# Row maxima turned by TensorE and picked back with 64-row matmuls; weighted values on four 32-column tiles, inverse sums spread by four copies

## The diff under test

- `maxima` writes the negated maxima of a sequence into columns 0 and 64 (b even) or 1 and 65 (b odd) of a zeroed tile `neg_wide`, 66 columns wide, for each of two query tiles. `turn_maxima` turns them with two matmuls per visit into rows of a bank of `score_t`, and ScalarE copies the rows out (`maxima_out`) to `max_rows`. This is done in the visit before the one that uses them.
- `shift` now adds them with one matmul per head of 64 rows x 512 columns, the stationary operand being `pick`, a 0/1 pattern. `shift_whole` is gone, and both shifts of a visit stand ahead of the projections.
- `sum_keys` and `weigh` put the two query tiles and two halves of the head dimension on 32-column tiles, so that a partition of 64 of the inverses serves both heads: 4 copies of 64 partitions for 8 of 32. The rows of `wo` are loaded in that order, by 4 copies where 1 was.
- The first and the last visits of each attention have an order of their own; GpSimd makes `pick` and zeroes two tiles at the start.

```diff
@@ -99,7 +99,9 @@
 v_pair = sb("v_pair", [P, tiles, P])
 ident_r = sb("ident_r", [P, P], F32R)
 ones = sb("ones", [P, 32])
-neg_max = sb("neg_max", [P, batches, 2 * seq_tiles], F32R)
+pick = sb("pick", [P, 2, P], F32R)
+neg_wide = sb("neg_wide", [P, seq_tiles, head_dim + 2], F32R)
+max_rows = sb("max_rows", [P, seq], F32R)
 probs_t = sb("probs_t", [P, batches, 2, seq_tiles, seq])
 key_sum = sb("key_sum", [P, batches, 2, seq])
 inv_rows = sb("inv_rows", [P, 2, 2 * P])
@@ -145,7 +147,8 @@
 qk_hi_out, qk_lo_out = sem("qk_hi_out"), sem("qk_lo_out")
 scored, maxed = sem("scored"), sem("maxed")
 shifted, exped, key_summed = sem("shifted"), sem("exped"), sem("key_summed")
-keys_scored = sem("keys_scored")
+rows_turned, rows_out = sem("rows_turned"), sem("rows_out")
+rows_ready = sem("rows_ready")
 sum_made, pv_made, inverted = sem("sum_made"), sem("pv_made"), sem("inverted")
 inv_spread = [sem("inv_spread0"), sem("inv_spread1")]
 heads_out_done, heads_scaled = sem("heads_out_done"), sem("heads_scaled")
@@ -255,8 +258,12 @@
         n = att_n(L, kind)
         at = slice(part * pairs // 2, (part + 1) * pairs // 2)
         sp.wait_ge(wo_used, n * halves + 1)
-        sp.dma_start(wo_sb[:, at, :], wo[n].rearrange("(i p) n -> p i n", p=P)[:, at, :]
-                     ).then_inc(wo_loaded, 16)
+        wo_rows = wo[n].rearrange("(i p) n -> p i n", p=P)
+        for hh in range(2):
+            for dims in range(2):
+                there, here = 64 * dims + 32 * hh, 64 * hh + 32 * dims
+                sp.dma_start(wo_sb[there:there + 32, at, :], wo_rows[here:here + 32, at, :]
+                             ).then_inc(wo_loaded, 16)
     def load_w_up(L, part):
         at = slice(part * hidden, (part + 1) * hidden)
@@ -289,12 +296,11 @@
         v = visit_n(n, c)
         sp.wait_ge(inverted, v + 1)
         sp.wait_ge(heads_scaled, max(v, 1))
-        for hh in range(2):
-            for k in range(seq_tiles):
-                for copy in range(2):
-                    there, here = 64 * hh + 32 * copy, 64 * hh + 32 * k
-                    sp.dma_start(inv_wide[there:there + 32, c, k, :], inv_rows[here:here + 32, c, :]
-                                 ).then_inc(inv_spread[c], 16)
+        for k in range(seq_tiles):
+            for dims in range(2):
+                there, here = 64 * dims, 64 * k
+                sp.dma_start(inv_wide[there:there + 64, c, k, :], inv_rows[here:here + 64, c, :]
+                             ).then_inc(inv_spread[c], 16)
     def copy_half(n, i, c):
         sp.wait_ge(pv_made, visit_n(n, c) if i > 0 else visit_n(n, 0) + 1)
@@ -350,8 +356,13 @@
     pool.affine_select(out=ident[:], in_=ident[:], compare_op=ALU.not_equal, fill=1.0, base=0,
                        pattern=[[-1, P]], channel_multiplier=1).then_inc(ident_ready, 1)
     pool.memset(ones[:], 1.0)
+    pool.memset(neg_wide[:].bitcast(F32), 0.0).then_inc(rows_ready, 1)
+    pool.memset(max_rows[:].bitcast(F32), 0.0).then_inc(rows_ready, 1)
     pool.wait_ge(ident_ready, 1)
     pool.tensor_copy(ident_r[:], ident[:]).then_inc(ident_ready, 1)
+    for r in range(2):
+        rows_of = [ident[:, 64 * hh + r:64 * hh + r + 1].broadcast_to([P, P]) for hh in range(2)]
+        pool.tensor_tensor(pick[:, r, :], rows_of[0], rows_of[1], ALU.add).then_inc(rows_ready, 1)
     pool.dma_start(rows_all[:], rows.rearrange("a n -> (a n)").partition_broadcast(P)
                    ).then_inc(rows_loaded, 16)
...
@@ -559,36 +570,22 @@
                                          start=(kt == 0 and part == 0), stop=False, skip_group_check=True)
         return m
-    def shift(n, b, rows_of_first):
-
-        if rows_of_first == 0:
-            pe.wait_ge(maxed, step_n(n, b) + 1)
-        else:
-            pe.wait_ge(keys_scored, visit_n(n, b // 2) + 1)
-        half_q = P // 2
+    def turn_maxima(n, c, to_bank):
+
+        pe.wait_ge(maxed, step_n(n, 2 * c + 2))
+        to = score_t_bank[to_bank]
         for s in range(seq_tiles):
-            for hh in range(2):
-                rows = rows_of_first ^ hh
-                at = slice(rows * half_q, (rows + 1) * half_q)
-                to = score_t_of(b, hh).rearrange("p (k s q) -> p k s q", s=seq_tiles, q=P)
-                j = hh * seq_tiles + s
-                m = nc.tensor.matmul(to[:, :, s, at], neg_max[at, b, j:j + 1].broadcast_to([half_q, P]),
-                                     ident_r[at, None, at].broadcast_to([half_q, seq_tiles, half_q]),
-                                     start=False, stop=(rows_of_first == 1 and s == seq_tiles - 1),
-                                     skip_group_check=True)
-        m.then_inc((keys_scored, shifted)[rows_of_first], 1)
-
-    def shift_whole(n, b):
-
-        pe.wait_ge(maxed, step_n(n, b) + 1)
+            m = nc.tensor.matmul(to[0:head_dim + 2, s * P:(s + 1) * P],
+                                 neg_wide[:, s, :], ident_r[:], start=True, stop=True, skip_group_check=True)
+        m.then_inc(rows_turned, 1)
+
+    def shift(n, b):
+
         for hh in range(2):
             to = score_t_of(b, hh).rearrange("p (k q) -> p k q", q=seq)
-            for s in range(seq_tiles):
-                j = hh * seq_tiles + s
-                m = nc.tensor.matmul(to[:, :, s * P:(s + 1) * P],
-                                     neg_max[:, b, j:j + 1].broadcast_to([P, P]),
-                                     ident_r[:, None, :].broadcast_to([P, seq_tiles, P]),
-                                     start=False, stop=(s == seq_tiles - 1), skip_group_check=True)
+            rows = max_rows[heads_of(hh), None, :].broadcast_to([head_dim, seq_tiles, seq])
+            m = nc.tensor.matmul(to, pick[heads_of(hh), b % 2, :], rows,
+                                 start=False, stop=True, skip_group_check=True)
         m.then_inc(shifted, 1)
     def sum_keys(n, c):
@@ -596,7 +593,7 @@
         pe.wait_ge(key_summed, step_n(n, 2 * c + 2))
         for r in range(2):
             for j in range(4):
-                hh, s = j // seq_tiles, j % seq_tiles
+                s, hh = j // 2, j % 2
                 m = nc.tensor.matmul(score_t_bank[0][32 * j:32 * (j + 1), r * P:(r + 1) * P], ones[:],
                                      key_sum[:, 2 * c + r, hh, s * P:(s + 1) * P],
                                      start=True, stop=True, skip_group_check=True)
@@ -608,9 +605,11 @@
         for r in range(2):
             b = 2 * c + r
             for kt in range(seq_tiles):
-                for hh in range(2):
-                    m = nc.tensor.matmul(pv_bank[heads_of(hh), r * seq:(r + 1) * seq],
-                                         v_pair[:, b * seq_tiles + kt, heads_of(hh)],
+                for j in range(4):
+                    dims, hh = j // 2, j % 2
+                    at = 64 * hh + 32 * dims
+                    m = nc.tensor.matmul(pv_bank[32 * j:32 * (j + 1), r * seq:(r + 1) * seq],
+                                         v_pair[:, b * seq_tiles + kt, at:at + 32],
                                          probs_t[:, b, hh, kt, :],
                                          start=(r == 0 and kt == 0), stop=(kt == seq_tiles - 1),
                                          skip_group_check=True)
@@ -618,26 +617,35 @@
     def score_visit(n, c, after, values=None):
-        late = values is not None and c == 1
-        if after is not None and not late:
+        opening, late = values is not None and c == 0, values is not None and c == 1
+        closing = after is None
+        if not (closing or opening or late):
             score_rows(*after)
-        if values is None or c == 1:
+        if not opening:
             pe.wait_ge(exped, step_n(n, 2 * c))
         if values is None:
             pe.wait_ge(inverted, visit_n(n, c) - 1)
+        if not (opening or closing):
+            pe.wait_ge(rows_out, visit_n(n, c) + 1)
         pe.wait_ge(qk_lo_out, proj_n(n, 2 * c + 2))
-        for r in range(2):
-            if values is not None and c == 0:
-                for hh in range(2):
-                    pe.wait_ge(*v_out_by(values, v_chunks - 4 + 2 * r + hh))
-            score_keys(n, 2 * c + r)
-            if r == 0:
-                shift(n, 2 * c, 0)
-                if late:
-                    score_rows(*after)
+        if opening:
+            for j in (v_chunks - 4, v_chunks - 3):
+                pe.wait_ge(*v_out_by(values, j))
+        score_keys(n, 2 * c)
+        if opening:
+            for j in (v_chunks - 2, v_chunks - 1):
+                pe.wait_ge(*v_out_by(values, j))
+            turn_maxima(n, c, 2)
+            score_rows(*after)
+        if opening or closing:
+            pe.wait_ge(rows_out, visit_n(n, c) + 1)
+        shift(n, 2 * c)
+        if late:
+            score_rows(*after)
+        score_keys(n, 2 * c + 1)
+        shift(n, 2 * c + 1)
         if after is not None:
             score_rows(after[0], after[1] + 1)
-        shift(n, 2 * c, 1)
     def project_visit(kind, n, c, first):
@@ -660,7 +668,8 @@
```

(28 more changed lines are left out.)

## The computation

```python
def _attention(x, cond, wq, wk, wv, wo, bo):
    B, Sq, _ = x.shape
    Sk = cond.shape[1]
    q = (x @ wq).reshape(B, Sq, N_HEADS, D_HEAD)
    k = (cond @ wk).reshape(B, Sk, N_HEADS, D_HEAD)
    v = (cond @ wv).reshape(B, Sk, N_HEADS, D_HEAD)
    scale = D_HEAD ** (-0.5)
    attn = jnp.einsum('bqhd,bkhd->bhqk', q, k) * scale
    attn = jax.nn.softmax(attn, axis=-1)
    out = jnp.einsum('bhqk,bkhd->bqhd', attn, v).reshape(B, Sq, N_HEADS * D_HEAD)
    return out @ wo + bo
h = _layernorm(x, g1, b1)
x = _attention(h, h, wq1, wk1, wv1, wo1, bo1) + x
h = _layernorm(x, g2, b2)
x = _attention(h, cond, wq2, wk2, wv2, wo2, bo2) + x
h = _layernorm(x, g3, b3)
proj = h @ w_ff1 + b_ff1
a, gate = jnp.split(proj, 2, axis=-1)
ff = a * jax.nn.gelu(gate, approximate=False) @ w_ff2 + b_ff2
return ff + x
```

## The kernel as it stood

| | |
|---|---|
| median of 3 runs | 659.55 us (659.06 to 663.83) |
| the profiled execution | 660.65 us, its span 658.7 us |
| TensorE (PE) busy | 616.6 us, 94% |
| its weight loads (PEld) busy | 493.7 us, 75% |
| VectorE, ScalarE, GpSimd busy | 435.8, 294.0, 331.8 us |
| mean granted TensorE clock | 0.986 |
| chain that ended last | PE 80%, SyncE's queue (SPq) 7%, issue 5%, DVE 4% |
| of it SPq L296, the spread of the inverses | 6% |
| a steady visit, from one `weigh` to the next (L612, 72.07 to 79.09) | 7.02 us |
| L575, `shift`, x512 | 43.1 us busy |
| L588, `shift_whole`, x256 | 41.0 us busy |
| L612, `weigh`, x1024 | 128.2 us busy, weight loads 69.4 us |
| L600, `sum_keys`, x1024, 128*32 tiles | 41.2 us busy, weight loads 24.1 us |
| L673, `project_out`: TensorE idle before it, for `heads_t` L420 | 11.3 us |
| L600: TensorE idle before it, for ScalarE's `probs_t` L866 | 4.0 us |
| the last `weigh` of the first attention, in the chain at 153.97 | 2.78 us |
| copies `inv_wide<-inv_rows` | 512, 1.8 us from issue to landing |

### Profiler output for the unedited kernel

How to read it: one execution, slowest core, us unless ns; L and a number is a source line. 1 busy time by engine, 2 the same in 40 slices (tenths; PEclk the granted TensorE clock), 3 DMA queues, 4 the chain that set the end, 5 groups by cost and what they waited for, 6 DMA issues and landing times.

```text
span 658.7 us, 17059 instructions
## 1 busy us (share of the span) xinstructions
PE 616.6 (94%) x6237; PEld 493.7 (75%) x6237; DVE 435.8 (66%) x654; ACT 294.0 (45%) x417; POOL 331.8 (50%) x401
## 2 busy tenths in 40 slices
PE   4989999998989999997989999999798999999897
PEld 3777777777777787776767777877686787777787
DVE  6567777733867777733757777777267777777273
ACT  2645455430645445431445455454135455454132
POOL 4236656763256656763121556666522756666320
PEclk9999999998999999998979999999999999999999
DMA  5003433330003422340001133323301132222201
GB/s 176 16 26 90 121 103 87 106 103 24 16 23 89 125 78 71 100 121 22 1 3 33 35 104 101 116 80 97 102 7 33 34 104 72 82 72 73 72 6 33
DMA packets 70873, 45.43 MB, mean 69 GB/s; under 512 B 11120, under 2 KB 67440, under 8 KB 70832
## 3 DMA queue, kind: packets, MB, share of 16 engines
q1 hardware_dynamic: 69568, 44.08, 23.6%
q0 software_dynamic: 80, 0.39, 0.2%
q10 hardware_dynamic: 1184, 0.41, 0.2%
HBM read 10.76 MB, written 0.52 MB: 17 GB/s over the span
## 4 chain that ended last, share of the span: by engine, by line
PE 80%; SPq 7%; issue 5%; DVE 4%; ACT 2%; POOL 1%; DMA 1%; POOLq 0%; DVEq 0%; ACTq 0%
PE pv L612 16%; PE score_t L557 13%; PE score L542 6%; PE pv L473 6%; PE score_t L473 6%; SPq L296 6%; PE score L673 5%; PE score_t L600 5%; PE proj L473 4%; PE score_t L588 4%; PE score_t L575 3%; PE score_t L478 3%; PE pv L478 2%; PE proj L478 2%; PE score L473 1%
## 5 line engine op out<-in xcount | busy, mean ns | idle before, releaser
L410 POOL TENSOR_TENSOR key_sum<-probs_t 128x512 f32<-128x512 f32 x128 | 164.1, 1284 | 157.3 <-ACT probs_t L866 156.6
L1054 DVE TENSOR_REDUCE neg_max<-score 128x4 fp32r<-128x1024 f32 x128 | 156.0, 1218 | 46.4 <-PE score L542 46.3
L866 ACT ACTIVATE probs_t<-score_t 128x1024 f32<-128x1024 f32 x128 | 130.0, 1022 | 120.5 <-PE score_t L575 120.5
L1062 DVE RECIPROCAL inv_rows<-score_t 128x256 f32<-128x256 f32 x64 | 112.5, 1757 | 61.6 <-PE score_t L600 61.6
L612 PE MATMUL pv<-probs_t,v_pair 128*64 128x256 f32 x1024 | 128.2, 394 | 0.2 <-DMA v_pair<-v_sb 0.2
L872 ACT ACTIVATE heads_t<-pv 128x512 f32 (+1 forms) x64 | 38.3, 598 | 152.2 <-PE pv L612 152.2
L420 POOL TENSOR_TENSOR heads_t<-heads_t,inv_wide 128x512 f32 (+1 forms) x64 | 82.2, 1284 | 43.5 <-issue 25.7
L612 PEld LDWEIGHTS pv<-probs_t,v_pair 128*64 128x64 f32 x1024 | 69.4, 140 | 42.2 <-issue 14.4
L557 PE MATMUL score_t<-q_hi,k_lo 64*128 64x256 f32 x512 | 76.6, 293 | 4.7 <-ACT probs_t L866 4.5
L673 PE MATMUL score<-wo_sb,heads_t 128*128 128x128 f32 x512 | 63.4, 282 | 11.3 <-POOL heads_t L420 11.3
L557 PE MATMUL score_t<-q_lo,k_hi 64*128 64x256 f32 x512 | 73.0, 279 | 0.0
(11 more groups left out here) (106 smaller groups left out, 948.7 us busy)
## 6 DMA issues: line engine op xcount, KB each, us to landing
v_pair<-v_sb SPq DMA_DIRECT2D x64, 256.0 KB, 2.7
inv_wide<-inv_rows SPq DMA_DIRECT2D x512, 32.0 KB, 1.8
wq_raw<-in_wq_dram SPq DMA_DIRECT2D x8, 256.0 KB, 3.2
wo_sb<-in_wo_dram SPq DMA_DIRECT2D x8, 256.0 KB, 2.9
wv_raw<-in_wv_self_dram SPq DMA_DIRECT2D x4, 256.0 KB, 4.7
wk_raw<-in_wk_self_dram SPq DMA_DIRECT2D x4, 256.0 KB, 5.0
w_up_raw<-in_w_up_dram SPq DMA_DIRECT2D x4, 256.0 KB, 3.0
wv_raw<-in_wv_cross_dram SPq DMA_DIRECT2D x4, 192.0 KB, 2.6
```

The lines of the kernel that those rows point to most:

```text
L410: pool.tensor_tensor(key_sum[:, b], p[:, :, 0, :], p[:, :, 1, :], ALU.add).then_inc(key_summed, 1)
L866: nc.scalar.activation(probs_t[:, b].rearrange("p h k q -> p (h k q)"), score_t[:, (b % 2) * 1024:(b % 2 + 1) * 1024], ACT.Exp).then_inc(e ...
L1054: nc.vector.tensor_reduce(neg_max[:, b, :], score[:].rearrange("p (u k) -> p u k", k=seq), AX.X, ALU.max, negate=True).then_inc(maxed, 1)
L1062: nc.vector.reciprocal(inv_rows[:, c, :], score_t_bank[0][:, 0:2 * P]).then_inc(inverted, 1)
```

## On the chip

Change in run time: -3.4%.

The changed kernel takes 637.28 us (median of 4 runs, 636.23 to 637.31) against 659.3 us for the kernel before on the same chip: ratio 0.966, 95% interval 0.962 to 0.969, so 3.4% faster. In a second comparison, on another occasion, it was 636.52 us with the same ratio (0.962 to 0.970). The profiled span fell from 658.7 to 635.5 us.

The account below looks back on a forecast made before the run. It took TensorE as never free in steady visits and held up at attention ends by queued inverse copies. 659.5 - 6 - 19 - 4 + 5 = 635.5 us, stated as 637, range 628 to 650 eight times in ten.

Parts of the forecast that it names:

- the three gains in the sum: Forecast savings: 6 us in the visits with projections, 19 us at attention ends, 4 us in each attention's last two visits.
- The ends of the attentions: End of each attention: the wait for scaled heads and slow matmuls behind it go, 4.7 us in each of four, 19 us.
- The two visits ahead of the last weighing but one: Last two visits of an attention: most of the 4.0 us wait for exponentials before the sums goes, 4 us.
- The steady visits: Visits with projections: shifts and turn save 0.2 us, part lost to a k_lo wait; 0.1 us each, 56 visits, 6 us.
- The weighing: Weighing in each visit: streams the same columns on four tiles instead of two, so stays at 1.88 us.
- The opposite way: Weighing in 64 visits: rises from 1.88 to about 2.5 us, 40 us more, ending at 676 us; slower given 0.06.
- The openings and the set-up: First visit of each attention pays 1 us for turn, copy and latency, 4 us in all; set-up costs 1 us.

Follow-up runs that it names:

- the layout and the copies alone: Kernel before with only the new weighing and sums on 32-column tiles, wo load order and four inverse copies, maxima as before: 639.42 us, ratio 0.972.
- the maxima alone: Changed kernel with the old weighing, sums, wo load and eight inverse copies, keeping only the new maxima and shifts: 659.45 us against 657.13, ratio 1.002.

## Review

### Why the prediction was right

It gave 637 us, and 637.28 us was measured. The main cause is the one it named: the number of copies in SyncE's queue. With eight copies of half the size put back into the changed kernel and nothing else altered, it took 659.17 us, ratio 1.001 to the kernel before, so the gain of 3.4% is gone as a whole. That the number is met within 0.3 us is partly luck: the three gains in the sum were off by 1.6 to 2.9 us each, in both directions, and 1.5 us was added to the sum with no reason given. Point by point:

- The ends of the attentions. It said that TensorE's wait of 2.84 us for the scaled heads and the low clock behind it would go in each of four, 4.7 us each, 19 us. By the traces the stretch from the last weighing but one to the next norm's transposes fell by 17.4 us: by 4.8, 5.3, 4.6 and 2.8 us. The wait went in all four. The low clock was there to be saved in three only; behind the fourth wait, of 2.46 us, the granted clock had stayed at 1.00. The mechanism was right, that a copy holds the queue for a time that does not depend on its size, though not 0.70 us: 0.59 us for one of 32 KB, 0.63 us from one to the next, and 0.60 us for one of 64 KB. The 0.70 came from sixteen copies in 11.15 us, of which one had held the queue 1.66 us.
- The two visits ahead of the last weighing but one, in which TensorE waited for the exponentials. It said 4 us, and they gave 6.9. With the layout and the copies alone they kept nearly their old length (6.15 and 5.77 us for 6.21 and 5.77; the changed kernel has 4.98 and 5.35), so this part belongs to the maxima. TensorE's idle time there for the exponentials fell from 4.0 to 0.7 us, as it said; where the other 3.6 us come from, beside the shorter shifts, was not taken apart.
- The steady visits. It said 0.1 us each, 6 us; they gave 0.08 us each, 3.7 us over 48 of them. It expected a small wait for the bank that VectorE reads for k_lo, the low part of k, and that wait came: 0.09 us before the weighing.
- The weighing. "I leave it at 1.88 us" was right for the weighing itself: from its start to the next product it takes 1.84 to 1.86 us on four tiles of 32 columns. What it missed is that such a weighing can start 0.09 to 0.18 us before the sums over the keys end, where on two tiles of 64 it was 0.07 us. So the shorter shifts (0.21 us) and the earlier start both ran into k_lo: in the changed kernel and in the runs with only one half of the change, the weighing starts 0.13 to 0.18 us behind its end. Each half alone brings a visit to 6.93 or 6.94 us, and both together are no better.
- The opposite way, that weighing with twice the matmuls would rise to 2.5 us and end at 676 us, did not come: the weighing takes 1.91 to 1.93 us in the timeline for 1.95, and its loads, twice as many of half the columns, are busy 62.3 us in all, where the old ones were 69.4.
- The openings and the set-up. It said 4 us for the turn, the copy and their latency, 1 us in each opening, and 1 us for the set-up; the traces show 4.8 and 0.8. In the opening the turned rows have to pass ScalarE before the first shift, and before the second exponential. But that costs 0.8 or 0.9 us in the first and third attention; the second and fourth grew by 1.5 and 1.6 us, with a low clock that the kernel before did not have there. When the changed kernel was run again, the fourth kept the full clock and grew by 0.6 us.
- The shares of the two halves of the change. The sum gave the maxima 5 us by themselves (6 + 4 of gain, 5 of cost). Alone, with the old queue, they gave nothing: 659.45 us, ratio 1.002. Their gain at the end of the attentions was taken again by a copy of v behind eight copies of inverses: in the first attention 2.22 us of waiting and a weighing of 3.60 us for 1.95. Beside the short queue they are worth 2 to 3 us by the traces. The layout and the copies alone give 0.972, the maxima alone 1.002, both 0.966.

Two rules of the Trainium skill bear on this. The Trainium skill's page "DMA: Bandwidth & Descriptors", in its anatomy of one DMA, gives a software-generated DMA a constant cost of some 2 us and puts most of it in the completion. These copies come from SyncE's hardware queue, and their median from issue to landing was 1.8 us for 32 KB and 2.0 us for 64 KB, which is of the same size; how much of it is completion, no trace here shows. What bounded this kernel was the 0.6 us that each copy held the queue, not the landing. The Trainium skill's page "TensorEngine Tiling (Array Packing)", under key properties, says that changing the tiling mode drains TensorE. With the second shift moved between the two projections the trace agrees for changes of tile height: the shift took 0.43 us for 0.23, and the first two matmuls of the projection behind it 0.66 us for 0.46.

### What to carry to other kernels

When small copies go through one queue in order, count them, not their bytes: lay the data out so that one copy serves more partitions, and look for the harm at the ends of stages, where little is left to hide the queue and the next load stands behind it. A saving in one part can be worth nothing while a queue behind it is full, so judge the halves of a change together as well as alone. And on TensorE keep matmuls of the same tile height together; a short one moved into a gap can cost more than the wait it fills.

### What the hardware showed that was not expected

- A change between 64-row and 128-row matmuls costs 0.2 us in either direction: the shift between the projections 0.43 to 0.44 us for 0.23, the first two matmuls of the projection behind it 0.66 us for 0.46.
- The same products on four tiles of 32 columns are not slower than on two of 64, though they are twice as many instructions: 1.91 to 1.94 us in the timeline for 1.95. They also overlap more with the sums before them, which are on tiles of 32 columns too: they start 0.09 to 0.18 us before the end of the sums, for 0.07 us.
- A break of 0.09 us before the weighing costs 0.29 us: the overlap of 0.18 us with the sums is lost with it.
- After 2.84 us of idle time in TensorE the granted clock over the next 5 us was 0.66 on average; after 2.22 us, a weighing at a granted clock of 0.50 took 3.60 us for 1.95. But after 2.46 us, at the end of the fourth attention before the change, it stayed at 1.00. The same opening of the changed kernel kept 1.00 in one execution, after 1.71 us of idle time, and fell to 0.66 over 5 us in another, after 1.74.
